# Statistics stage with four input buffers, weights prepared in its middle, and twiddles loaded on another queue and earlier

## The chip, the cores and the metric

The kernel runs on one core of a Trainium2 chip, as a single program. The metric is device time in microseconds: the median of three runs of the kernel before is 3172.54 us (3171.48 to 3176.75). One further execution was recorded by the hardware profiler; all rows below come from that one.

## The reference, cut to what matters

The input x is 32 images of 48 channels of 56 x 56 pixels, in f32. Three layers follow one another:

```
xn  = batchnorm(x; gamma1, beta1)            # mean and variance over images and pixels
qkv = 1x1 convolution of xn                  # 4 heads, windows of 49 tokens
x   = x + proj(softmax(q k^T * scale) v)     # 7x7 windows, 64 per image
x   = x + mlp(batchnorm(x; gamma2, beta2))   # 48 -> 192 -> 48, gelu
t   = tokens of x                            # 3136 tokens of 48 channels
t   = t + fourier_mixer(layernorm(t))        # 96 channels, DFT over the tokens, gated, inverse DFT
t   = t + ffn(layernorm(t))                  # values rounded to an fp8 (e5m2) and an fp16 format
```

Both batch norms take mean and variance over the whole batch, so nothing that uses the normalised x can begin before all of x has been read once.

## The kernel before, in words

Two images make a pair: image b of a pair lies on partitions 64b to 64b+47, so that a pair fills 96 of 128 partitions, and the other partitions are zeroed once. There are 16 pairs (PAIRS). The program is three blocks one after the other; each block has one instruction stream per engine, and all engines meet at the end of a block.

**Stage 1, statistics.** SyncE first adds the credits of all steps to their semaphores, then issues three loads (`weights`, `weights_to_prepare`, `constants`, L302 to L304), waits until GpSimd has zeroed the two input buffers `x_stats_in` (L315), and then loads pair after pair, two transfers of 588 KB for each (L311). The load of a pair waits until VectorE has finished the pair that lay in the same buffer (`xstat`, L369). VectorE begins with the preparation of weights: it waits for the three loads, adds a small constant to three variances (L336 to L338), casts weights to fp8 (L340 to L347), waits for GpSimd, which raises the variances to the power -1/2 (L320 to L322), and multiplies out scales and offsets (L350 to L363). Only then comes the loop over pairs: seven bn_stats for each pair (L369), and after the last pair the aggregation and a short chain between VectorE, TensorE and GpSimd that gives scale and bias of the first batch norm (bn_dve, bn_pe, bn_pool).

**Stage 2, attention.** It works on 128 groups (an image row of windows for a pair). GpSimd zeroes five buffers first (L420, L421: `x_group`, `x_residual`, `v`, `shifted`, `x_mid_group`), each adding one to the semaphore `s_init2`; SyncE, ScalarE and VectorE wait for all five. SyncE then loads for each group its pixels in window order (`x_group`, L409) and the same pixels for the residual (`x_residual`, L413). VectorE zeroes four PSUM banks (L678) and normalises the group (L641); TensorE, ScalarE and VectorE compute attention; GpSimd adds the residual and stores to `x_mid` in DRAM (L430, L434). At the end the statistics of the second batch norm are aggregated by the same short chain.

**Stage 3, MLP, Fourier mixer and feed-forward.** SyncE issues the loads of two tables of twiddle factors (`forward_twiddles`, L806, and `inverse_twiddles`, L807), waits until GpSimd has zeroed the chunk buffers `xmid_chunk` (L835), and then loads the chunks of `x_mid` (L787), all on its one queue. ScalarE applies the batch norm to a chunk (`mlp_in`, L842), and TensorE begins with the MLP (L987 is the helper that records all matmuls of this stage). The first pair's MLP uses no twiddles; they are read first by the second DFT. VectorE zeroes the eight PSUM banks (L1314) at the start.

Within a stage, order and overlap are set by hand: each engine's instruction stream has a fixed order, and semaphores (`step` objects with credits) say when an instruction may go.

Of the kernel before, what the change touches and what calls it, by code (L numbers as in the profile page):

```python
# [18 lines left out]
B, C, HH, WW = 32, 48, 56, 56  # L19
# [83 lines left out]
def build(nc, x, wpack, cpack, twiddles, out):  # L103
# [12 lines left out]
    with ctx:  # L116
# [3 lines left out]
        def sem(name):  # L120
            return ctx.enter_context(nc.semaphore(name))
# [3 lines left out]
        def step(name, per, credit):  # L125
            steps.append(Step(sem(name), per, credit))
            return steps[-1]
# [45 lines left out]

        s_w = sem("weights_loaded")
# [4 lines left out]
        s_pads = sem("pads_zeroed")  # L179
        s_x = [sem(f"x_loaded{e}") for e in range(2)]  # L180
# [5 lines left out]
        xstat = step("x_stats_done", 1, 2)  # L186
# [38 lines left out]
        s_init2 = sem("attention_buffers_zeroed")  # L225
        s_zero = sem("score_banks_zeroed")
# [63 lines left out]
        with ExitStack() as part:  # L290
            xb = sb("x_stats_in", [128, 2, N], at=part)
# [4 lines left out]
            @block.sync  # L296
            def _(sp):
                for s in steps:
                    sp.sem_inc(s.sem, s.per * s.credit)
                for s in out_st:  # L300
                    sp.sem_inc(s, 32)
                sp.dma_start(wsb[:, :], wpack[:, 0:W_N]).then_inc(s_w, 16)  # L302
                sp.dma_start(psb[:, :], wpack[:, W_N:W_N + P_N]).then_inc(s_w, 16)
                sp.dma_start(csb[:, :], cpack).then_inc(s_w, 16)  # L304
                sp.wait_ge(s_pads, 1)
                with sp.Fori(0, PAIRS // 2) as j:
                    for e in range(2):

                        sp.wait_ge(xstat.sem, xstat.done(2 * j + e - 2))
                        for b in range(2):  # L310
                            sp.dma_start(xb[64 * b:64 * b + C, e, :], x_pair[2 * j + e, b]).then_inc(s_x[e], 16)  # L311

            @block.gpsimd
            def _(pool):
                nc.gpsimd.memset(xb[:, :, :], 0.0).then_inc(s_pads, 1)  # L315
# [10 lines left out]
            def _(dve):  # L326
# [7 lines left out]

                dve.wait_ge(s_w, 48)
# [12 lines left out]

                dve.wait_ge(s_prep_pow, 3)
# [15 lines left out]
                with dve.Fori(0, PAIRS // 2) as j:  # L365
                    for e in range(2):
                        dve.wait_ge(s_x[e], 32 * (j + 1))
                        for k in range(NCH):
                            ins = nc.vector.bn_stats(st[:, bass.ds(2 * j + e, 1), k, :],  # L369
                                                     xb[:, e, k * CH:(k + 1) * CH])  # L370
                        ins.then_inc(xstat.sem, 1)
# [9 lines left out]
        with ExitStack() as part:  # L381
# [19 lines left out]
            def _(sp):  # L401
                sp.wait_ge(s_init2, 5)
# [14 lines left out]
            def _(pool):  # L417

                for buf in (raw, res, v, p):
                    nc.gpsimd.memset(buf.ap(), 0.0).then_inc(s_init2, 1)  # L420
                nc.gpsimd.memset(xm.ap(), 0.0).then_inc(s_init2, 1)  # L421
                pool.wait_ge(s_init2, 5)
# [17 lines left out]
            def _(act):  # L440
# [55 lines left out]
                act.wait_ge(s_init2, 5)  # L496
# [129 lines left out]
            def _(dve):  # L626
# [49 lines left out]

                for n in range(4):
                    nc.vector.memset(bank[n][:, :], 0.0).then_inc(s_zero, 1)  # L678
                dve.wait_ge(s_init2, 5)
# [21 lines left out]
        with ExitStack() as part:  # L701
# [15 lines left out]
            f2 = sb("forward_twiddles", [128, K1, 2 * NJ], at=part)  # L717
            i2 = sb("inverse_twiddles", [128, NJ, NA], at=part)
            s_tw = sem("twiddles_loaded")
# [62 lines left out]
            def _(sp):  # L782
# [13 lines left out]
                def body(f, m, t):  # L796
# [9 lines left out]
                sp.dma_start(f2[:, :, :].rearrange("p k j -> p (k j)"), twiddles[:, 0:TW_F2]).then_inc(s_tw, 16)  # L806
                sp.dma_start(i2[:, :, :].rearrange("p k j -> p (k j)"), twiddles[:, TW_F2:TW_F2 + TW_I2])\  # L807
                    .then_inc(s_tw, 16)
# [643 lines left out]
```

## Time and profile before

| what | value |
|---|---|
| median of three runs | 3172.54 us |
| profiled execution, its own time | 3180.14 us |
| its span, first to last instruction | 3178.5 us |
| TensorE (matmul) busy | 2722.8 us, 86% |
| TensorE weight loads busy | 1894.4 us, 60% |
| VectorE busy | 2050.2 us, 65% |
| ScalarE busy | 2067.8 us, 65% |
| GpSimd busy | 481.4 us, 15% |
| mean DMA rate over the span | 39 GB/s |
| mean granted clock of TensorE | 0.977 |

A busy share is an average over stages with different limits: the first stage uses nearly no TensorE, the second and third are dense on it. Times below are microseconds from the start of the span. "Granted clock" is the share of TensorE's full speed (2.4 GHz) that the throttle granted, so 0.50 is the lower level of 1.2 GHz. The "DMA share" is the mean busy share of the 16 DMA engines; in a short window it can come out a little over 1.

### The profile page before, as it was taken

To read this page: it belongs to the slowest core of one execution; us is meant where nothing else is said; L and a number is where in the kernel's file an instruction comes from. 1 tells how busy PE (TensorE), PEld (TensorE's weight loads), DVE (VectorE), ACT (ScalarE), POOL (GpSimd) and SP (SyncE) were. 2 spreads that over 40 slices of the span, in tenths; PEclk is the share of its full clock that TensorE was granted. 3 is DMA by queue.
4 is the path that set the end of the run, shared out by engine and by line. 5 is a ranking of instruction groups with operands and counts; after the bars stand their busy time and mean duration, and the time that the engine had idled before them with its cause. 6 is when DMAs were issued, how large, how long until landed. Compare 5 with 4: busy or idle time off the path is not lost.

```text
span 3178.5 us, 134827 instructions
## 1 busy us (share of the span) xinstructions
PE 2722.8 (86%) x56872; PEld 1894.4 (60%) x56872; DVE 2050.2 (65%) x3862; ACT 2067.8 (65%) x4353; POOL 481.4 (15%) x625
## 2 busy tenths in 40 slices
PE   0069999999999688999898999989998999999987
PEld 0057777777777555664664655646646556566464
DVE  2468888888888634646657557466475574674665
ACT  0057777777777556757658667577586585775764
POOL 3022222222222200001011011010010110100101
PEclk9999999999999899999999999999999999999997
DMA  6922222222222200001011010010010100100001
GB/s 114 148 47 66 65 63 66 65 63 66 65 63 66 88 17 17 13 22 32 4 31 29 5 32 16 19 32 12 23 32 2 33 21 13 32 15 20 21 6 28
DMA packets 146430, 124.87 MB, mean 39 GB/s; under 512 B 106064, under 2 KB 139856, under 8 KB 144336
## 3 DMA queue, kind: packets, MB, share of 16 engines
q1 hardware_dynamic: 137936, 101.19, 14.6%
q0 software_dynamic: 8192, 19.28, 1.8%
q8 instruction: 234, 3.83, 0.5%
q14 instruction: 68, 0.56, 0.1%
HBM read 81.86 MB, written 38.54 MB: 38 GB/s over the span
## 4 chain that ended last, share of the span: by engine, by line
PE 39%; ACT 11%; DVE 10%; issue 4%; DMA 0%; DVEq 0%; POOL 0%; POOLq 0%; ACTq 0%; SPq 0%
PE bank L987 39%; ACT gate_t L877 4%; ACT var_rstd L862 3%; DVE gate_t L1212 2%; DVE ffn_hidden L1248 2%; DVE gate_u L1208 2%; ACT gate_u L886 1%; DVE gated L1222 1%; DVE ffn_y L1244 1%; ACT squares L854 1%; ACT var_rstd L865 1%; ACT mlp_in L842 1%; DVE tokens_front L1237 1%; DVE mixer_tokens L1188 1%; ACT mixer_out L896 1%
## 5 line engine op out<-in xcount | busy, mean ns | idle before, releaser
L823 POOL TENSOR_TENSOR out_chunk<-tokens_tail,ffn_o 128x448 f32<-128x448 f32 x112 | 116.3, 1039 | 1845.3 <-DVE ffn_o L1253 1845.3
L631 DVE TENSOR_REDUCE max<-bank 113x16 f32<-113x784 f32 x256 | 248.0, 969 | 64.6 <-PE bank L545 64.6
L987 PE MATMUL bank<-mlp_in,weights 64*128 64x448 f32 (+1 forms) x672 | 227.4, 596 | 64.8 <-DVE tokens_front L1237 25.9
L634 DVE TENSOR_TENSOR shifted<-bank,max 113x784 f32<-113x784 f32 x256 | 249.8, 976 | 32.8
L987 PEld LDWEIGHTS bank<-forward_twiddles,dft 128*96 128x96 f32 x1600 | 198.2, 168 | 113.7 <-DVE gate_t L1212 62.4
L470 ACT ACTIVATE probsT<-bank 113x392 f32<-113x392 f32 x512 | 228.4, 507 | 53.5 <-PE bank L561 53.5
L987 PE MATMUL bank<-forward_twiddles,dft 128*96 128x128 f32 x1600 | 219.8, 281 | 31.3 <-DVE gate_t L1212 22.4
L877 ACT ACTIVATE gate_t<-bank,weights 96x256 f32<-96x256 f32 (+1 forms) x416 | 207.6, 552 | 49.9 <-PE bank L987 49.9
L1266 DVE SCALAR_TENSOR_TENSOR tokens_tail<-bank,bn_offset_col,tokens_tail 128x490 f32<-128x490 f32 (+1 forms) x112 | 76.4, 683 | 242.6 <-PE bank L987 242.6
L987 PE MATMUL bank<-wa,mixer_tokens 128*49 128x96 f32 x4096 | 191.9, 261 | 43.5 <-DVE mixer_tokens L1188 43.5
L545 PE MATMUL bank<-k,q 64*49 64x98 f32 x8192 | 202.7, 247 | 26.1 <-issue 25.4
L987 PEld LDWEIGHTS bank<-wa,mixer_tokens 128*49 128x49 f32 x4096 | 188.7, 134 | 55.1 <-DVE mixer_tokens L1188 55.1
L854 ACT ACTIVATE squares<-bank 128x448 f32<-128x448 f32 x224 | 120.1, 536 | 155.8 <-PE bank L987 155.8
L987 PE MATMUL bank<-squares,constants 128*128 128x448 f32 x448 | 206.0, 548 | 17.2 <-ACT var_rstd L862 17.1
L545 PEld LDWEIGHTS bank<-k,q 64*49 64x49 f32 x8192 | 180.1, 121 | 67.4 <-issue 67.3
L430 POOL TENSOR_TENSOR x_mid_group<-proj_out,x_residual 128x392 f32<-128x392 f32 x128 | 129.6, 1012 | 551.8 <-DVE proj_out L655 549.9
L965 ACT COPY dft<-bank 128x500 f32<-128x500 f32 x64 | 34.4, 537 | 272.5 <-PE bank L987 270.6
L848 ACT ACTIVATE mlp_hidden<-bank 128x448 f32<-128x448 f32 x336 | 167.8, 556 | 61.8 <-PE bank L987 61.5
L1208 DVE SCALAR_TENSOR_TENSOR gate_u<-bank,weights,gate_t 96x256 f32<-96x256 f32 (+1 forms) x208 | 97.3, 468 | 169.6 <-ACT gate_t L877 168.3
L987 PE MATMUL bank<-mlp_hidden,weights 128*64 128x448 f32 (+1 forms) x672 | 204.3, 559 | 0.0
L987 PE MATMUL bank<-constants,mixer_in 113*64 113x50 f32 x6144 | 201.2, 223 | 0.7 <-ACT mixer_in L959 0.7
L561 PE MATMUL bank<-constants,shifted 49*128 49x49 f32 x4096 | 180.2, 227 | 16.7 <-DVE shifted L634 2.0
(118 smaller groups left out, 5880.1 us busy)
## 6 DMA issues: line engine op xcount, KB each, us to landing
x_stats_in<-x_dram SPq DMA_DIRECT2D x32, 588.0 KB, 10.3
x_group<-x_dram SPq DMA_DIRECT2D x256, 73.5 KB, 2.6
x_residual<-x_dram SPq DMA_DIRECT2D x256, 73.5 KB, 1.9
x_mid<-x_mid_group POOLq DMA_DIRECT2D x256, 73.5 KB, 2.1
xmid_chunk<-x_mid SPq DMA_DIRECT2D x224, 84.0 KB, 2.1
out_dram<-out_chunk SPq DMA_DIRECT2D x224, 84.0 KB, 1.9
forward_twiddles<-twiddles_dram SPq DMA_DIRECT2D x1, 1600.0 KB, 6.6
inverse_twiddles<-twiddles_dram SPq DMA_DIRECT2D x1, 1568.0 KB, 10.7
```

The source lines that it names most:

```text
L430: nc.gpsimd.tensor_tensor(xm[:, o, :], xt[:, o, :], res[:, e, :], ALU.add)\
L470: nc.scalar.activation(pt[PROW, e, :, h2, b, :, :], T[h2][PROW, 0:2 * W4 * WT].rearrange("p (r w t) -> p r w t", r=2, w=W4), ACT.Exp, scal ...
L545: ins = nc.tensor.matmul(psum[64 * h2:64 * h2 + WT, 2 * b + r, n * 2 * WT:(n + 1) * 2 * WT], q[own, e, b, n, h2, :], k[own, e, b, n, :, :] ...
L561: ins = nc.tensor.transpose(T[h2][:, at:at + WT], p[rows, b, r, n, :, :].rearrange("p s t -> p (s t)"), c("ident", rows)[:, rows])
L631: nc.vector.tensor_reduce(top, src, AX.X, ALU.max).then_inc(mxs.sem, 1)
L634: nc.vector.tensor_tensor(p[PROW, b, :, :, :, 0:WT].rearrange("p r w s t -> p r (w s) t"), src, top.unsqueeze(3).to_broadcast([64 + WT, 2, ...
L823: nc.gpsimd.tensor_tensor(ob[:, k % 2, :], xb[:, tok], o16[:, k % 2, :], ALU.add)\
L848: nc.scalar.activation(hid[:, k % 2, j, :], bank_of["up", HB * k + j][:, 0:CH], ACT.Gelu)\
L854: nc.scalar.activation(sq[:, n % (LAG + 1), :], bank_of["xc" + ln, n][:, 0:CH], ACT.Square)\
L877: nc.scalar.activation(tr[:, n % TR, j, 0:cnt * NJ].rearrange("p (k f) -> p k f", f=NJ), xr[:, :, 0, :], ACT.Identity, bias=w(bi, slice(0, ...
L987: return nc.tensor.matmul(dst, lhs, rhs, start=start, stop=stop)
L1208: nc.vector.scalar_tensor_tensor(tile(ur, j), xi, col, tile(tr, j), ALU.mult, ALU.add)\
```

## The change

Three places are changed.

In stage 1 the buffer `x_stats_in` holds four pairs, each with a semaphore of its own for zeroing and for loading. VectorE zeroes buffer 0, GpSimd buffers 1 to 3. SyncE issues the loads of pairs 0 and 1 first, then the three weight loads, then pairs 2 and 3, then adds the credits, and then loads pairs 4 to 15, each when the pair four before it is done. VectorE does the statistics of pairs 0 and 1, the first half of the preparation, the statistics of pairs 2 to 7, the second half of the preparation, and the statistics of pairs 8 to 15. The loops over pairs are written out.

In stage 2 SyncE waits for the zeroing of `x_group` and `x_residual` only (a semaphore for each). VectorE zeroes `x_group` and `shifted` ahead of the PSUM banks; GpSimd zeroes `x_residual`, `v` and `x_mid_group`. The other engines wait for `v`, `x_mid_group` and `shifted`.

The two twiddle tables get space of their own for the whole program, and ScalarE issues their loads at the start of stage 2, behind its table load; stage 3 no longer issues them.

```diff
+        f2 = sb("forward_twiddles", [128, K1, 2 * NJ])
+        i2 = sb("inverse_twiddles", [128, NJ, NA])
+        s_tw = sem("twiddles_loaded")
-        s_pads = sem("pads_zeroed")
-        s_x = [sem(f"x_loaded{e}") for e in range(2)]
+        s_pads = [sem(f"pads_zeroed{e}") for e in range(4)]
+        s_x = [sem(f"x_loaded{e}") for e in range(4)]
-        xstat = step("x_stats_done", 1, 2)
+        xstat = step("x_stats_done", 1, 4)
+        s_raw0 = sem("x_group_zeroed")
+        s_res0 = sem("x_residual_zeroed")
...
-            xb = sb("x_stats_in", [128, 2, N], at=part)
+            xb = sb("x_stats_in", [128, 4, N], at=part)
             @block.sync
             def _(sp):
+                def load(i):
+                    for b in range(2):
+                        sp.dma_start(xb[64 * b:64 * b + C, i % 4, :], x_pair[i, b]).then_inc(s_x[i % 4], 16)
+
+                for i in range(4):
+                    sp.wait_ge(s_pads[i], 1)
+                    load(i)
+                    if i == 1:
+                        sp.dma_start(wsb[:, :], wpack[:, 0:W_N]).then_inc(s_w, 16)
+                        sp.dma_start(psb[:, :], wpack[:, W_N:W_N + P_N]).then_inc(s_w, 16)
+                        sp.dma_start(csb[:, :], cpack).then_inc(s_w, 16)
                 for s in steps:
                     sp.sem_inc(s.sem, s.per * s.credit)
                 for s in out_st:
                     sp.sem_inc(s, 32)
-                sp.dma_start(wsb[:, :], wpack[:, 0:W_N]).then_inc(s_w, 16)
-                sp.dma_start(psb[:, :], wpack[:, W_N:W_N + P_N]).then_inc(s_w, 16)
-                sp.dma_start(csb[:, :], cpack).then_inc(s_w, 16)
-                sp.wait_ge(s_pads, 1)
-                with sp.Fori(0, PAIRS // 2) as j:
-                    for e in range(2):
-
-                        sp.wait_ge(xstat.sem, xstat.done(2 * j + e - 2))
-                        for b in range(2):
-                            sp.dma_start(xb[64 * b:64 * b + C, e, :], x_pair[2 * j + e, b]).then_inc(s_x[e], 16)
+                for i in range(4, PAIRS):
+                    sp.wait_ge(xstat.sem, xstat.done(i - 4))
+                    load(i)
...
-                nc.gpsimd.memset(xb[:, :, :], 0.0).then_inc(s_pads, 1)
+                for e in range(1, 4):
+                    nc.gpsimd.memset(xb[:, e, :], 0.0).then_inc(s_pads[e], 1)
...
+                def stats(i):
+                    dve.wait_ge(s_x[i % 4], 32 * (i // 4 + 1))
+                    for k in range(NCH):
+                        ins = nc.vector.bn_stats(st[:, i, k, :], xb[:, i % 4, k * CH:(k + 1) * CH])
+                    ins.then_inc(xstat.sem, 1)
+
+                nc.vector.memset(xb[:, 0, :], 0.0).then_inc(s_pads[0], 1)
+                stats(0)
+                stats(1)
                 dve.wait_ge(s_w, 48)
...
+                for i in range(2, 8):
+                    stats(i)
                 dve.wait_ge(s_prep_pow, 3)
...
-                with dve.Fori(0, PAIRS // 2) as j:
...
+                for i in range(8, PAIRS):
+                    stats(i)
...
-                sp.wait_ge(s_init2, 5)
+                sp.wait_ge(s_raw0, 1)
+                sp.wait_ge(s_res0, 1)
...
-                for buf in (raw, res, v, p):
+                nc.gpsimd.memset(res.ap(), 0.0).then_inc(s_res0, 1)
+                for buf in (v, xm):
                     nc.gpsimd.memset(buf.ap(), 0.0).then_inc(s_init2, 1)
-                nc.gpsimd.memset(xm.ap(), 0.0).then_inc(s_init2, 1)
-                pool.wait_ge(s_init2, 5)
+                pool.wait_ge(s_init2, 3)
...
                 act.preload_act_table_set("natural_log_exp_and_others")
-                act.wait_ge(s_init2, 5)
+                act.dma_start(f2[:, :, :].rearrange("p k j -> p (k j)"), twiddles[:, 0:TW_F2]).then_inc(s_tw, 16)
+                act.dma_start(i2[:, :, :].rearrange("p k j -> p (k j)"), twiddles[:, TW_F2:TW_F2 + TW_I2])\
+                    .then_inc(s_tw, 16)
+                act.wait_ge(s_init2, 3)
...
+                nc.vector.memset(raw.ap(), 0.0).then_inc(s_raw0, 1)
+                nc.vector.memset(p.ap(), 0.0).then_inc(s_init2, 1)
                 for n in range(4):
                     nc.vector.memset(bank[n][:, :], 0.0).then_inc(s_zero, 1)
-                dve.wait_ge(s_init2, 5)
+                dve.wait_ge(s_init2, 3)
...
-            f2 = sb("forward_twiddles", [128, K1, 2 * NJ], at=part)
-            i2 = sb("inverse_twiddles", [128, NJ, NA], at=part)
-            s_tw = sem("twiddles_loaded")
...
-                sp.dma_start(f2[:, :, :].rearrange("p k j -> p (k j)"), twiddles[:, 0:TW_F2]).then_inc(s_tw, 16)
-                sp.dma_start(i2[:, :, :].rearrange("p k j -> p (k j)"), twiddles[:, TW_F2:TW_F2 + TW_I2])\
-                    .then_inc(s_tw, 16)
                 sp.wait_ge(s_init3, 1)
```

## Rows read from the trace of the kernel before

**Rows 1.** Windows by stage: stretch, length, busy of five engines, clock, DMA share, GB/s.
```profile
0.00:169.00 169.00, 1.15 (x4) 1.00 (x4) 69.91 (x145) 0.00 (x0) 30.39 (x10) 1.00 0.74 123
...
1099.20:1112.00 12.80, 0.08 (x2) 0.11 (x2) 3.88 (x8) 1.05 (x2) 1.96 (x1) 0.50 0.92 319
```

**Rows 2.** Timeline of stage 1: start, length, engine, line, operation, idle before and releaser.
```profile
0.88 5.32 POOL L315 MEMSET x_stats_in<- 128x6272 f32 x1 [0.29 <-POOLq L1445]
4.76 0.40 SPq L302 DMA_DIRECT2D weights<-weights_dram  x1
...
14.65 15.68 POOL L320 TENSOR_TENSOR bn_scale<-bn_scale,minus_half 128x96 f32<-128x96 f32 x1 [8.33 <-DVE bn_scale_col L338]
...
38.96 0.26 DVE L350 TENSOR_TENSOR bn_scale<-bn_scale,weights_to_prepare 128x96 f32<-128x96 f32 x1 [22.54 <-POOL bn_scale_col L322]
...
42.69 7.47 DVE L369 BATCH_NORM_STATS2 x_stats<-x_stats_in 128x448 f32 x14 [0.36 <-DVE bn_offset_col L363]
...
65.08 3.79 DVE L369 BATCH_NORM_STATS2 x_stats<-x_stats_in 128x448 f32 x7 [4.01 <-DMA x_stats_in<-x_dram]
...
158.11 3.79 DVE L369 BATCH_NORM_STATS2 x_stats<-x_stats_in 128x448 f32 x7 [3.40 <-DMA x_stats_in<-x_dram]
161.93 3.19 DVE L198 BATCH_NORM_AGGREGATE mean_var<-x_stats 128x2 f32<-128x672 f32 x1
```

**Rows 3.** Windows of stage 1, columns as in rows 1.
```profile
4.00:6.00 2.00, 0.00 (x0) 0.00 (x0) 0.00 (x0) 0.00 (x0) 2.00 (x1) 1.00 0.20 20
14.00:23.00 9.00, 0.00 (x0) 0.00 (x0) 2.04 (x11) 0.00 (x0) 8.35 (x1) 1.00 1.00 181
23.00:47.00 24.00, 0.00 (x0) 0.00 (x0) 7.27 (x22) 0.00 (x0) 15.85 (x3) 1.00 0.00 1
81.00:120.00 39.00, 0.00 (x0) 0.00 (x0) 19.24 (x36) 0.00 (x0) 0.00 (x0) 1.00 0.98 155
```

**Rows 4.** DMA issues of the page: transfer, queue, count, KB each, median us to landing.
```profile
xmid_chunk<-x_mid SPq DMA_DIRECT2D x224, 84.0 KB, 2.1
inverse_twiddles<-twiddles_dram SPq DMA_DIRECT2D x1, 1568.0 KB, 10.7
```

**Rows 5.** Timeline of the start of stage 2, columns as in rows 2.
```profile
169.13 1.28 ACT L495 ACT_TABLE_LOAD   x1 [169.13 <-PEq L290]
...
169.32 2.11 DVE L678 MEMSET bank<- 128x512 f32 x4 [0.68 <-PEq L290]
169.82 1.40 POOL L420 MEMSET x_residual<- 128x1568 f32 x1
171.17 1.80 POOL L420 MEMSET v<- 128x2048 f32 x1
...
174.66 0.75 POOL L421 MEMSET x_mid_group<- 128x784 f32 x1
176.04 1.52 SPq L409 DMA_DIRECT2D x_group<-x_dram  x2
...
179.83 0.63 DVE L641 TENSOR_SCALAR xn_group<-x_group,bn_scale,bn_bias 128x392 f32<-128x392 f32 x1 [8.40 <-issue]
```

**Rows 6.** Timeline of the start of stage 3, columns as in rows 2.
```profile
1099.24 0.37 SPq L806 DMA_DIRECT2D forward_twiddles<-twiddles_dram  x1
...
1099.43 4.27 DVE L1314 MEMSET bank<- 128x512 f32 x8 [0.67 <-PEq L381]
1099.67 0.42 SPq L807 DMA_DIRECT2D inverse_twiddles<-twiddles_dram  x1
1101.23 4.61 SPq L787 DMA_DIRECT2D xmid_chunk<-x_mid  x10
1110.95 1.41 ACT L842 ACTIVATE mlp_in<-xmid_chunk,bn_bias,bn_scale 128x448 f32<-128x448 f32 x2 [23.87 <-DMA xmid_chunk<-x_mid]
```

**Rows 7.** Windows around TensorE's start in stage 3, columns as in rows 1.
```profile
1112.00:1115.00 3.00, 3.00 (x6) 0.92 (x6) 0.00 (x0) 2.62 (x4) 0.00 (x0) 0.50 0.03 8
1115.00:1120.00 5.00, 4.28 (x15) 1.51 (x16) 0.21 (x1) 3.36 (x6) 0.00 (x0) 0.99 0.00 0
```

More of the change, by code:

```diff
@@ L363, in _ @@
                 link(nc.vector.tensor_tensor(c2o[:, :], w("bn2b"), c2o[:, :], ALU.subtract))
-                with dve.Fori(0, PAIRS // 2) as j:
[L366 to L371, printed above, removed]
+                for i in range(8, PAIRS):
+                    stats(i)
                 dve.wait_ge(xstat.sem, xstat.done(PAIRS - 1))
```

## The prediction

> **What bounds the kernel now.** I read the windows by stage first, then the timeline of each stage's start, then finer windows of the first stage. The change touches the first 180 us and some 13 us around 1100 us, so the dense attention and MLP loops are left out: what is won or lost at a stage's start moves all that follows, since all engines meet at each stage's end.
>
> In stage 1 the reader is to see that VectorE has 69.9 us of work in 169 us while the DMA engines are busy 0.74 of the time [rows 1]. From 65 us on VectorE does a pair in 3.79 us and then waits about 4 us for the next; from 65.08 to 158.11 us lie 12 such periods, 7.75 us each [rows 2]. Meanwhile the DMA share is 0.98 at 155 GB/s [rows 3]: the transfers set the pace there, and VectorE is half idle. But from 23 to 47 us the DMA share is 0.00 [rows 3]. Both buffers are full then, and VectorE can't empty them: it stands in the preparation, 22.5 us of it waiting for GpSimd's powers, and its first statistics begin at 42.69 [rows 2]. So the stage is a saturated stream with a hole of 24 us.
>
> Stage 2 begins at 169.13 us, but its first normalisation at 179.83, that is 10.7 us later: GpSimd's zeroing ends at 174.66 + 0.75 = 175.41, SyncE's first load goes at 176.04, and 3.79 us later its data are used [rows 5]. Stage 3 begins at 1099.24 and its first ScalarE work at 1110.95, which waited for a chunk of x_mid issued at 1101.23 [rows 6]. The median time of such a load is 2.1 us [rows 4]; here the two twiddle loads stand ahead of it on the same queue, and the DMA share is 0.92 throughout [rows 1].
>
> **Stage 1, the hole.** With four buffers SyncE queues pairs 0 and 1, the weights, and pairs 2 and 3 before it needs VectorE at all. Pair 4 needs the statistics of pair 0. At the steady pace pair 0 is complete some 8 us after its first byte and its statistics 3.8 us later, about 17 us into the run; SyncE's credits, which before filled at most the 3.9 us from 0.88 to 4.76 [rows 2], are then done. The queue is filled for four pairs, until beyond 35 us, so it does not run dry, and later each load is issued with three pairs still ahead of it. The hole closes: 24.0 us.
>
> First byte: before, the weights are issued at 4.76 [rows 2], and a share of 0.20 in the 2 us up to 6 puts the first byte at 5.6 [rows 3], 0.84 later. Now VectorE zeroes 3136 columns first. No row shows VectorE zeroing SBUF; its nearest is PSUM, 2.11 us for 4 x 512 columns [rows 5], 1.03 ns a column, so 3.2 us from about 0.9. First byte at 4.1 + 0.84 = 5.0: 0.6 us won. Ends: half that zeroing time wins 2.2 us; if VectorE has to wait for GpSimd's first buffer (half of 5.32 us [rows 2]) the start is 2.0 us later than before.
>
> Pace: the first two pairs ran at 181 GB/s, share 1.00, the later ones at 155, share 0.98 [rows 3]. In pair times that is 7.75 x 155/181 = 6.64 us against 7.75. With a queue that is never empty I take 155/0.98, 7.6 us, for all 16 pairs, as the long steady stretch is the nearest row: the 14 later pairs win 14 x 0.15 = 2.1, the first two lose 2 x 0.96 = 1.9. The weights' own transfer is in both versions. Sum for stage 1: -24.0 - 0.6 - 0.2 = -24.8. Ends: 155 unchanged for all pairs and the late start, -24.0 + 2.2 + 2.0 = -19.8; 181 for all, -24.0 - 0.6 - 15.5 = -40.1.
>
> The Trainium skill's page "SBUF — State Buffer", section "Can I just issue two DMAs to hit both halves?", says that a transfer to partitions 0 to 63 or 64 to 127 reaches half of the ports, and that two such transfers in flight gain 6% only. By it more queued pairs can give 7.75/1.06 = 7.31 us a pair at best, stage 1 would win 29.5 and not 40.1; the row with 181 against 155 GB/s, 17%, is beyond that rule, so it does not shut out the faster end.
>
> **The moved preparation.** Its first half (2.04 us of VectorE [rows 3]) and second half (38.96 to 42.33, 3.4 us [rows 2]) now lie between statistics, where VectorE has 7.6 - 3.8 = 3.8 us to spare in every pair: cost nothing. The weights come two pairs later, about 15 us, so GpSimd's powers, 14.65 to 38.85 before [rows 2], run from about 30 to 54. VectorE asks for them behind pair 7, whose data come at 5.0 + 8 x 7.6 = 66 us plus what the weights take of the stream, at most 9 us (first byte 5.6, powers begun at 14.65). That is a cover of 12 to 21 us; if it went, each us late would hold the statistics of pair 8 and all behind them, up to that many us. The written-out loops cost nothing for the same spare time. The added waits for zeroed buffers hold only SyncE; the last, for GpSimd's third piece at 0.88 + 8.0 = 8.9, has only credits and pair 3 behind it, needed tens of us later. The end of the stage, from the last statistics to 169.13, is as before.
>
> **Stage 2, fewer waits against twiddles.** With nothing in the way: GpSimd's `x_residual` takes 1.40, VectorE's `x_group` 784 x 1.03 = 0.8; SyncE goes 0.63 behind the zeroing as before, at 2.0 after the stage's start, and data are used 3.79 later, at 5.8. VectorE is zeroing until 0.2 + 0.8 + 2.1 + 2.1 = 5.2, GpSimd until 1.40 + 1.80 + 0.75 = 4.0 [rows 5], so neither is later. That wins 10.7 - 5.8 = 4.9.
>
> But ScalarE issues the twiddles at about 0.2 (1.5 if the table load of 1.28 goes first [rows 5]), ahead of SyncE. No row shows two such queues at once. The nearest is stage 3, where loads issued 2 us behind the twiddles were used 11.7 us after the twiddles' issue [rows 6], that is after they had landed (1099.67 + 10.7 [rows 4, 6]). I take this: 0.2 + 11.7 = 11.9 against 10.7, a loss of 1.2; with the late issue 2.5. Ends: +2.5 to -4.9. ScalarE's two issues themselves cost nothing: it has no other work before TensorE's first product, which needs the first normalisation.
>
> The Trainium skill, "DMA: Bandwidth & Descriptors", section "Queues, rings and completion order", says that each engine takes turns between queues by packets, so a small load on another queue need not wait for all of a large one. By it the start would lie between the two ends; no run here shows it yet.
>
> **Stage 3.** SyncE still waits for `xmid_chunk` and issues at 1101.23. With 0.42 for the second half's issue and 2.1 to landing [rows 4, 6] and some 0.2 to start, ScalarE begins at about 1104.0 and not 1110.95: 7.0 won. VectorE's eight banks end at 1103.70 [rows 6], so TensorE, 0.9 us behind ScalarE, is not held. It restarts at the lower clock level (0.50, then 0.99 from 1115 [rows 7]); I expect the same 3 us of it, shifted. Ends: 6.0, if it stays slow a little longer, to 7.3. The twiddles are needed only a whole pair later, so nothing waits for them.
>
> **Sum** against the profiled execution: -24.8 + 1.2 - 7.0 = -30.6, 3180.14 - 30.6 = 3149.5. That execution lies 7.6 us above the median of the runs, so 3141.9 is forecast for the median.
>
> **Rivals.**
> A, the deep queue keeps the pace of the first two pairs, 181 GB/s: stage 1 wins 40.1, the time is 3172.5 - 45.9 = 3126.6. For it: that row, with two pairs queued [rows 3]. Against: the long stretch also had at least one pair queued at share 0.98. (By the skill's 6% it would be 3137.)
> B, the first group loads pass the twiddles on their own queue: stage 2 wins 4.9 and the time is 3172.5 - 24.8 - 4.9 - 7.0 = 3135.8. For it: separate queues. Against: the twiddles alone fill the engines at share 0.92.
> C, slower than before: four pairs open at once slow each other, as their transfers press on the same SBUF partitions. It decides from 7.6 + 30.6/16 = 9.5 us a pair on; at 10 us a pair (120 GB/s) the time is 3180.3. Against: the share is already 0.98 with fewer, and the stretch with two full pairs was the faster one.
> D, the hole only moves: loads 2 and 3, behind the weights, or SyncE's credits leave the queue dry for as long. Then 3172.5 - 0.8 + 1.2 - 7.0 = 3165.9.
>
> **Chances.** Forecast 0.54, A 0.22, B 0.14, D 0.06, C 0.04. Some 0.2% (6.3 us) is what can be told from no change; D lies on that edge. So faster 0.92, same 0.04, slower 0.04. The range: the fast ends together, -40.1 - 4.9 - 7.3 = -52.3, give 3120; the slow ends, -19.8 + 2.5 - 6.0 = -23.3, give 3149. With the 5 us that the runs spread, 3118 to 3154; D and C stay outside.
>
> **What would show it.** In the profile after: a DMA share near 1 from 5 us until the last pair, with no stretch at 0.00; VectorE waiting about 3.8 us before each pair, and none at the powers; the aggregation at about 137 us; the first normalisation 11 to 12 us behind the second stage's start, `x_group` landing only with the twiddles; the first `mlp_in` about 4.8 us behind the third stage's start. The prediction is wrong if pairs take under 7 or over 8 us, if the queue runs dry, or if the powers hold VectorE.

## The result, and the profile after

The changed kernel took 3139.36 us (median of four runs, 3119.96 to 3146.9) against 3174.22 us for the kernel before, timed beside it: a ratio of 0.9881, 95% interval 0.9834 to 0.9927, clear of the 0.2% that can be told from no change. The forecast was 3141.9 us, with a range of 3118 to 3154. Its profiled execution took 3142.37 us with a span of 3140.7; before, 3178.5, so 37.8 us less.

The first stage after, as a timeline (start, length, engine, line, operation, idle before and releaser):

```profile
0.88 8.01 POOL L325 MEMSET x_stats_in<- 128x3136 f32 x3 [0.29 <-POOLq L1461]
1.61 2.67 DVE L351 MEMSET x_stats_in<- 128x3136 f32 x1 [1.61 <-PEq L1461]
4.31 2.10 SPq L305 DMA_DIRECT2D x_stats_in<-x_dram  x4
...
14.93 3.79 DVE L348 BATCH_NORM_STATS2 x_stats<-x_stats_in 128x6 f32<-128x448 f32 x7 [10.64 <-DMA x_stats_in<-x_dram]
...
27.99 15.68 POOL L330 TENSOR_TENSOR bn_scale<-bn_scale,minus_half 128x96 f32<-128x96 f32 x1 [18.99 <-DVE bn_scale_col L357]
...
41.91 3.79 DVE L348 BATCH_NORM_STATS2 x_stats<-x_stats_in 128x6 f32<-128x448 f32 x7 [3.42 <-DMA x_stats_in<-x_dram]
...
51.64 0.54 POOL L332 TENSOR_TENSOR bn_scale_col<-bn_scale_col,minus_half 128x1 f32<-128x1 f32 x1
...
75.09 0.24 DVE L371 TENSOR_TENSOR bn_scale<-bn_scale,weights_to_prepare 128x96 f32<-128x96 f32 x1
...
127.92 3.78 DVE L348 BATCH_NORM_STATS2 x_stats<-x_stats_in 128x6 f32<-128x448 f32 x7 [3.04 <-DMA x_stats_in<-x_dram]
131.73 3.19 DVE L201 BATCH_NORM_AGGREGATE mean_var<-x_stats 128x2 f32<-128x672 f32 x1
```

The first statistics begin at 14.93 us, not 42.69 [rows 2]. The powers on GpSimd end at 52.2 (51.64 and 0.54) and VectorE uses them at 75.09 without a wait. From pair 3 (41.91) to pair 15 (127.92) lie 12 periods of 7.17 us, where they were 7.75. The aggregation begins at 131.73, 30.2 us sooner.

The DMA engines in that stage, as windows (stretch, length, busy time of five engines, clock, DMA share, GB/s):

```profile
5.00:20.00 15.00, 0.00 (x0) 0.00 (x0) 3.79 (x7) 0.00 (x0) 4.00 (x3) 1.00 1.00 162
20.00:27.00 7.00, 0.00 (x0) 0.00 (x0) 3.78 (x7) 0.00 (x0) 0.00 (x0) 1.00 1.06 281
27.00:60.00 33.00, 0.00 (x0) 0.00 (x0) 17.04 (x39) 0.00 (x0) 24.20 (x3) 1.00 1.02 167
60.00:128.00 68.00, 0.00 (x0) 0.00 (x0) 37.15 (x78) 0.00 (x0) 0.00 (x0) 1.00 0.96 161
```

No stretch at 0.00 is left [against rows 3]; the window at 281 GB/s holds the weights, which go to all partitions.

The starts of stages 2 and 3 after, in one timeline:

```profile
138.95 1.28 ACT L512 ACT_TABLE_LOAD   x1 [138.95 <-PEq L295]
138.98 0.39 ACTq L513 DMA_DIRECT2D forward_twiddles<-twiddles_dram  x1
139.18 0.71 DVE L697 MEMSET x_group<- 128x784 f32 x1 [0.73 <-PEq L295]
139.40 0.45 ACTq L514 DMA_DIRECT2D inverse_twiddles<-twiddles_dram  x1
...
141.05 1.54 SPq L426 DMA_DIRECT2D x_group<-x_dram  x2
...
150.74 0.63 DVE L661 TENSOR_SCALAR xn_group<-x_group,bn_scale,bn_bias 128x392 f32<-128x392 f32 x1 [6.50 <-issue]
...
1068.43 1.96 POOL L851 MEMSET xmid_chunk<- 128x2240 f32 x1 [1.08 <-POOLq L397]
...
1070.42 19.32 SPq L806 DMA_DIRECT2D xmid_chunk<-x_mid  x14
1072.94 0.76 ACT L858 ACTIVATE mlp_in<-xmid_chunk,bn_bias,bn_scale 128x448 f32<-128x448 f32 x1 [16.27 <-DMA xmid_chunk<-x_mid]
```

Stage 2 starts at 138.95, as before 7.2 us behind the start of the aggregation; its first group load is issued 2.1 us later and not 6.9, yet its first normalisation comes 11.8 us after the start, 10.7 before [rows 5]. Stage 3 starts at 1068.43 and ScalarE 4.5 us later, 11.7 before [rows 6].

So the 37.8 us are, stretch by stretch: aggregation 30.2 sooner; start of stage 2 to first normalisation 1.1 longer; from there to stage 3 917.7 against 919.4, 1.7 shorter; start of stage 3 to the first `mlp_in` 7.2 shorter; the rest 2067.8 against 2067.6, 0.2 longer.

### The profile page after: what moved, and what is told of

Its sections match the earlier page's. It is cut to its first block, busy times and chain, and to the rows that moved or that the text cites. A ratio compares the mean times of both kernels' runs of the same rounds, so it can differ in the third digit from the quotient of the medians.

```text
span 3140.7 us, 134598 instructions
## 1 busy us (share of the span) xinstructions
PE 2717.5 (87%) x56872; PEld 1889.3 (60%) x56872; DVE 2055.5 (65%) x3865; ACT 2067.4 (66%) x4353; POOL 481.6 (15%) x625
## 4 chain that ended last, share of the span: by engine, by line
PE 40%; ACT 12%; DVE 10%; issue 4%; DVEq 0%; POOL 0%; DMA 0%; POOLq 0%; ACTq 0%; SPq 0%
PE bank L1003 40%; ACT gate_t L893 4%; ACT var_rstd L878 3%; DVE gate_t L1228 2%; DVE ffn_hidden L1264 2%; ACT gate_u L902 2%; DVE gate_u L1224 2%; DVE gated L1238 2%; ACT squares L870 1%; DVE ffn_y L1260 1%; ACT var_rstd L881 1%; ACT mlp_in L858 1%; DVE tokens_front L1253 1%; ACT ffn_y L920 1%; DVE mixer_tokens L1204 1%
## 5 line engine op out<-in xcount | busy, mean ns | idle before, releaser
L447 POOL TENSOR_TENSOR x_mid_group<-proj_out,x_residual 128x392 f32<-128x392 f32 x128 | 129.7, 1013 | 553.5 <-DVE proj_out L675 551.6
## 6 DMA issues: line engine op xcount, KB each, us to landing
inverse_twiddles<-twiddles_dram ACTq DMA_DIRECT2D x1, 1568.0 KB, 10.6
```

Source lines behind the costliest of these rows:

```text
L447: nc.gpsimd.tensor_tensor(xm[:, o, :], xt[:, o, :], res[:, e, :], ALU.add)\
```

## The experiments

Theories to tell apart: the three places add up, each by its own mechanism (the hole; the twiddles in front of the group loads; the twiddles in front of the chunk loads). Against it: that the deep queue, not the order, closed the hole; that something other than the twiddles holds the first normalisation; and, for the pace of the pairs, that it depends on the depth of the queue, on the execution, or on the partitions that a transfer reaches.

**e1, stage 1 alone.** The waits and twiddles of the later stages are as before:

```diff
-                sp.wait_ge(s_raw0, 1)
-                sp.wait_ge(s_res0, 1)
+                sp.wait_ge(s_init2, 5)
...
+                sp.dma_start(f2[:, :, :].rearrange("p k j -> p (k j)"), twiddles[:, 0:TW_F2]).then_inc(s_tw, 16)
...
                 sp.wait_ge(s_init3, 1)
```

> Only the first stage's part of the change; the waits at the start of the attention stage and the twiddle loads at the start of the third stage are as before. Theory (the stages' gains add up): the aggregation of the statistics lies at about 131.7 us as in the changed kernel (161.9 before), first normalisation 10.7 us after the second stage's start, first mlp_in 11.7 us after the third stage's start, so the time is about 30 us under before, about 3143 us. Rival (the third stage's gain is partly a matter of clock, and not of the loads): the start times are those, but the total is nearer the changed kernel's, within 3 us of it.

Measured: 3153.59 us, ratio 0.993 (0.9905 to 0.9956), a gain of 20 us and not 30. The starts are as the theory has them: first normalisation 10.4 us after its stage's start, `mlp_in` at 1082.10, 11.5 us after 1070.62. The profiled span is 3149.4, 29.1 us under that of before; but that execution of before lies 7.6 us above its median, and the expectation had set a difference of two profiles against medians. The aggregation lies at 134.1, not 131.7: the same first stage does not take the same time in each execution, and e12 is on that. The rival wanted a time within 3 us of the changed kernel's; this one is 14 us above it, but the intervals overlap, so the times alone do not exclude it.

**e2, twiddles back in stage 3**, all else as changed.

```diff
-                act.dma_start(f2[:, :, :].rearrange("p k j -> p (k j)"), twiddles[:, 0:TW_F2]).then_inc(s_tw, 16)
...
+                sp.dma_start(f2[:, :, :].rearrange("p k j -> p (k j)"), twiddles[:, 0:TW_F2]).then_inc(s_tw, 16)
...
                 sp.wait_ge(s_init3, 1)
```

> First stage and waits as changed, twiddles loaded at the start of the third stage as before. Theory (the twiddles hold the first group loads in the second stage): without them the first normalisation is 5.8 us after the stage's start and not 11.8, so the attention stage begins 4.9 us sooner than before; first mlp_in 11.7 us after the third stage's start; in all about 6 us won in one place and 7 us lost in the other against the changed kernel, so within 3 us of it. Rival (something else holds the first normalisation, as the zeroing on VectorE or a cold start of the loads): it stays at 10 to 12 us, and the time is 7 us above the changed kernel.

Measured: 3147.97 us (0.9914, 0.9897 to 0.993). The starts of its stages 2 and 3, as a timeline:

```profile
145.95 1.28 ACT L512 ACT_TABLE_LOAD   x1 [145.95 <-PEq L295]
151.76 0.63 DVE L658 TENSOR_SCALAR xn_group<-x_group,bn_scale,bn_bias 128x392 f32<-128x392 f32 x1 [0.51 <-issue]
...
1071.18 1.97 POOL L851 MEMSET xmid_chunk<- 128x2240 f32 x1 [1.08 <-POOLq L397]
...
1082.96 1.41 ACT L858 ACTIVATE mlp_in<-xmid_chunk,bn_bias,bn_scale 128x448 f32<-128x448 f32 x2 [24.08 <-DMA xmid_chunk<-x_mid]
```

The first normalisation is 5.8 us after the start, the unhindered end of the prediction's sum, so the twiddles are what holds it in the changed kernel; the price is 11.8 us to the first `mlp_in`. The time missed its expectation: it is 8.6 us above the changed kernel's and not within 3, though only 4.3 above that of e12. Its profiled execution had its aggregation 7 us later than the first one of the changed kernel, at 138.7.

**e3, twiddles after ScalarE's first group.**

```diff
                 group(0, 0, before=False)
+                act.dma_start(f2[:, :, :].rearrange("p k j -> p (k j)"), twiddles[:, 0:TW_F2]).then_inc(s_tw, 16)
+                act.dma_start(i2[:, :, :].rearrange("p k j -> p (k j)"), twiddles[:, TW_F2:TW_F2 + TW_I2])\
+                    .then_inc(s_tw, 16)
                 with act.Fori(0, GROUPS // 2 - 2) as j:
```

> As changed, but ScalarE issues the twiddle loads after its work on the first group, not at the start of the attention stage. Theory: the first normalisation is 5.8 us after the stage's start, and the group loads that now share the engines with the twiddles have two groups (some 15 us) of lead, so nothing stalls; first mlp_in 4.5 us after the third stage's start; some 5 to 6 us under the changed kernel. Rival (the loads of groups 2 and 3 are held up as the first ones were): VectorE waits for x_group at the third or fourth normalisation for 3 to 6 us, and the time is that of the changed kernel.

Measured: 3141.49 us (0.9899, 0.9879 to 0.9918), the time of the changed kernel. The first normalisation does come after 5.85 us, but from the fourth to the fifth lie 13.2 us, 8.7 in the changed kernel. The rival's number was right and its mechanism was not: VectorE does not wait for x_group. TensorE stands still, and then runs at the lower clock. The timeline of that stretch:

```profile
158.81 0.46 PE L581 MATMUL bank<-constants,shifted 49*128 49x49 f32 x8
...
162.11 0.67 PE L581 MATMUL bank<-constants,shifted 49*128 49x49 f32 x8 [2.85 <-issue]
162.70 0.95 PEld L539 LDWEIGHTS bank<-xn_group,weights 64*64 64x64 f32 x16
162.70 1.58 PE L539 MATMUL bank<-xn_group,weights 64*64 64x196 f32 x16
```

And its windows (columns as above):

```profile
155.00:160.00 5.00, 3.96 (x156) 3.13 (x152) 3.41 (x4) 3.15 (x7) 0.00 (x0) 1.00 0.81 259
160.00:165.00 5.00, 2.89 (x42) 2.08 (x44) 1.41 (x3) 1.53 (x4) 0.00 (x0) 0.63 0.96 406
165.00:170.00 5.00, 5.00 (x119) 4.10 (x119) 1.74 (x3) 3.09 (x7) 1.01 (x1) 0.68 0.05 14
```

"issue" says that TensorE waited 2.85 us for nothing that the profile names, while the twiddles filled the DMA engines (share 0.96). The profile lists a DMA queue for instructions, and it shows one packet of it between 159 and 160 us, as TensorE stops. In e8 TensorE stops at the same matmuls for 3.14 us beside the same loads, again with one such packet at the start of the gap. Instructions held up behind the twiddles would look like this; that is an inference and was not tested.

**e4, twiddles alone**, on the kernel before.

```diff
+                act.dma_start(f2[:, :, :].rearrange("p k j -> p (k j)"), twiddles[:, 0:TW_F2]).then_inc(s_tw, 16)
+                act.dma_start(i2[:, :, :].rearrange("p k j -> p (k j)"), twiddles[:, TW_F2:TW_F2 + TW_I2])\
+                    .then_inc(s_tw, 16)
                 act.wait_ge(s_init2, 5)
```

> Kernel before, with the twiddle loads alone moved to ScalarE at the start of the attention stage, its old waits kept. Theory: the group loads are issued 6.9 us after the stage's start, when some 60% of the twiddles are through; they land with the twiddles, first normalisation at 11.5 to 12 us against 10.7; first mlp_in 4.5 us after the third stage's start, 7 us sooner; so 5 to 7 us under before. Rival (the loads of the old place cost nothing, as something else is late next): the time is that of before within 2 us.

Measured: 3169.07 us, 0.9987 (0.9977 to 0.9997), 4 us under before, a little less than the 5 to 7 expected. First normalisation 11.2 us after its stage's start (174.70 against 163.51); from the start of stage 3 to the end 2072.9 us against 2079.3. So in the profiles this move wins about 6 us and gives 0.5 back. This kernel's first stage is that of before, and its aggregation lies at 156.3, not at 161.9.

**e5, two buffers, and e6, eight buffers**, with the order of the changed kernel.

```diff
-            xb = sb("x_stats_in", [128, 4, N], at=part)
+            xb = sb("x_stats_in", [128, 2, N], at=part)
...
-                for i in range(4, PAIRS):
-                    sp.wait_ge(xstat.sem, xstat.done(i - 4))
+                for i in range(2, PAIRS):
+                    sp.wait_ge(xstat.sem, xstat.done(i - 2))
```

> As changed, but with two input buffers in the first stage: the new order (pairs 0 and 1, weights, preparation between statistics) without the deep queue. Theory (the hole goes by the order, the faster pace by the depth of the queue): pairs at 7.75 us as before, no hole, aggregation at about 139 to 141 us. Rival 1 (depth does nothing for the pace, the pace just varies): 7.1 us a pair, aggregation at about 132 us. Rival 2 (the hole is closed by the depth): a new hole of several us behind the weights, aggregation beyond 145 us.

> As changed, but with eight input buffers. Theory (a deeper queue lets the engines drift apart and so share the partitions better): under 7.1 us a pair, 6.6 or less, aggregation at about 124 to 128 us. Rival (the queue of the changed kernel is never empty, more depth adds nothing): 7.0 to 7.2 us a pair, aggregation within 3 us of 131.7.

Measured: 3147.92 us (0.9905, 0.9887 to 0.9922) with two, 3143.11 us (0.9905, 0.9878 to 0.9932) with eight; aggregation at 138.1 and 128.7. The window 40 to 110 us, columns as above, with two buffers:

```profile
40.00:110.00 70.00, 0.00 (x0) 0.00 (x0) 36.92 (x76) 0.00 (x0) 13.20 (x3) 1.00 1.01 158
```

With four, the changed kernel:

```profile
40.00:110.00 70.00, 0.00 (x0) 0.00 (x0) 39.95 (x82) 0.00 (x0) 12.19 (x3) 1.00 1.02 169
```

With eight:

```profile
40.00:110.00 70.00, 0.00 (x0) 0.00 (x0) 40.71 (x83) 0.00 (x0) 12.24 (x3) 1.00 1.01 174
```

And, for the next experiment, e7 with its two queues:

```profile
40.00:110.00 70.00, 0.00 (x0) 0.00 (x0) 46.53 (x101) 0.00 (x0) 24.20 (x3) 1.00 1.02 181
```

With two buffers there is no hole either: the order closed it, and rival 2 of e5 falls. That the depth of the queue sets the pace is not shown: the four-buffer executions alone lie between 154 and 175 GB/s (e12), so both 158 and 174 are within what four buffers give. In time for a pair these are 7.67 us with two and 6.88 with eight, against 6.84 to 7.66 with four.

**e7, halves on two queues.**

```diff
+            @block.scalar
+            def _(act):
+                for i in range(PAIRS):
+                    if i < 4:
+                        act.wait_ge(s_pads[i], 1)
+                    else:
+                        act.wait_ge(xstat.sem, xstat.done(i - 4))
+                    act.dma_start(xb[64:64 + C, i % 4, :], x_pair[i, 1]).then_inc(s_x[i % 4], 16)
```

> As changed, but the half of each pair that goes to partitions 64 to 111 is issued by ScalarE on its own queue, the half for partitions 0 to 47 by SyncE. Theory (the pace is set by the halves: transfers to one half of the partitions press on each other, and engines that take turns between two queues work on both halves at once): well under 7.1 us a pair, 4.5 to 6, aggregation at 95 to 120 us, 12 to 35 us under the changed kernel. Rival (the pace is the engines' own for rows of this kind, or two transfers to the two halves gain 6% only): 6.7 to 7.2 us a pair, within 8 us of the changed kernel.

Measured: 3140.87 us (0.9881, 0.9863 to 0.9899), the changed kernel's time; aggregation at 124.8. The rate from 40 to 110 us is 181 GB/s, but that window mixes two things. The order suffered: the constants landed 35.1 us behind their issue, 20.1 in the changed kernel, as the weights on SyncE's queue now shared the engines with ScalarE's whole queue. Waits up to 60 us (who waited for whom, total, times, longest):

```profile
DVE bn_scale L363 <- DMA constants<-constants_dram: 17.6, 1, 17.6
```

VectorE stood 17.6 us for the weights, 0.8 us in the changed kernel. Later, when both queues hold pairs, the rate is higher. The window 80 to 110 us, columns as above, of e7:

```profile
80.00:110.00 30.00, 0.00 (x0) 0.00 (x0) 20.41 (x42) 0.00 (x0) 0.00 (x0) 1.00 1.01 201
```

Of e8, which issues the same loads:

```profile
80.00:110.00 30.00, 0.00 (x0) 0.00 (x0) 21.76 (x43) 0.00 (x0) 0.00 (x0) 1.00 1.02 216
```

And of e3, the fastest there of the executions on one queue, which lie between 156 and 183:

```profile
80.00:110.00 30.00, 0.00 (x0) 0.00 (x0) 18.37 (x35) 0.00 (x0) 0.00 (x0) 1.00 1.02 183
```

There e7 takes 6.0 us for a pair and e8 5.6, as the theory asked and less than the rival's 6.7 to 7.2. What missed is the stage as a whole: the late weights used up most of what the rate won.

**e8, e3 and e7 together**: ScalarE's loads of e7 and the twiddles of e3.

```diff
+                    act.dma_start(xb[64:64 + C, i % 4, :], x_pair[i, 1]).then_inc(s_x[i % 4], 16)
...
                 group(0, 0, before=False)
+                act.dma_start(f2[:, :, :].rearrange("p k j -> p (k j)"), twiddles[:, 0:TW_F2]).then_inc(s_tw, 16)
```

> Halves on two queues and the twiddles issued after ScalarE's first group. Theory: the gains of the two edits add up, 17 to 40 us under the changed kernel. Rival (neither does anything): the time of the changed kernel.

Measured: 3130.21 us (0.9853, 0.9827 to 0.9879); aggregation at 121.1, first normalisation after 5.6 us, again 12.3 us from the fourth to the fifth. Neither expectation was met: it is 9 us under the changed kernel and 13 under e12, less than the theory's least of 17.

**e9, twiddles behind the last pair**, on SyncE's queue in stage 1.

```diff
                 for i in range(4, PAIRS):
                     sp.wait_ge(xstat.sem, xstat.done(i - 4))
                     load(i)
+                sp.dma_start(f2[:, :, :].rearrange("p k j -> p (k j)"), twiddles[:, 0:TW_F2]).then_inc(s_tw, 16)
+                sp.dma_start(i2[:, :, :].rearrange("p k j -> p (k j)"), twiddles[:, TW_F2:TW_F2 + TW_I2])\
+                    .then_inc(s_tw, 16)
```

> As changed, but SyncE issues the twiddle loads in the first stage, on its own queue behind the last pair, so that they run while the scale and bias of the batch norm are worked out and the second stage's buffers are zeroed. Theory (the engines are idle for some 14 us there and the twiddles take 10): first normalisation 5.8 us after the second stage's start and not 11.8, no stall later in the attention stage, first mlp_in 4.5 us after the third stage's start; about 6 us under the changed kernel, 2 to 10 with the spread of the first stage's pace. Rival (the twiddles still run when the group loads are issued, or hold up the last pair): first normalisation at 8 to 12 us, or the aggregation later; the time of the changed kernel.

Measured: 3137.53 us (0.9876, 0.9851 to 0.99), 6 us under the changed kernel timed beside it (e12), though the intervals overlap. Its second stage:

```profile
141.38 1.28 ACT L515 ACT_TABLE_LOAD   x1 [141.38 <-PEq L295]
...
143.48 1.54 SPq L429 DMA_DIRECT2D x_group<-x_dram  x2
...
146.99 0.63 DVE L661 TENSOR_SCALAR xn_group<-x_group,bn_scale,bn_bias 128x392 f32<-128x392 f32 x1 [0.32 <-issue]
```

First normalisation after 5.6 us, the fourth to the fifth 8.3 us: the twiddles run where the engines were idle, and nothing stalls. The theory holds in the trace of the second stage. The aggregation, at 134.2, is 4.4 us later than in e12 but within the 129.3 to 138.7 of that stage (e12), so a hold-up of the last pair, the rival, is neither shown nor excluded.

**e10, x over all 128 partitions.** The statistics need no pairs: 1536 rows (a channel of an image each) are 12 tiles of 128. The tiles repeat their channels every third, so three aggregates (mean, and variance plus squared mean) are averaged by three matmuls.

```diff
+    x_rows = x.rearrange("b c h w -> (b c) (h w)").rearrange("(t p) n -> t p n", p=128)
...
-                    for b in range(2):
-                        sp.dma_start(xb[64 * b:64 * b + C, i % 4, :], x_pair[i, b]).then_inc(s_x[i % 4], 16)
+                    sp.dma_start(xb[:, i % 4, :], x_rows[i]).then_inc(s_x[i % 4], 16)
...
+            for r in range(3):
+                ins = nc.tensor.matmul(bank[0][:, 0:2], c("cls")[:, 128 * r:128 * r + 128], mv3[:, r, :],
+                                       start=r == 0, stop=r == 2)
```

> As changed, but the first stage reads x as 12 tiles of 128 rows (a row is a channel of an image) over all 128 partitions, one transfer each, and not as 16 pairs over two times 48 partitions; the statistics of the tiles are joined by channel with three matmuls in place of one, and no buffer is zeroed. Same bytes. Theory (the pace of the pairs comes from the partitions that a transfer reaches, not from the engines or from DRAM): rates as the twiddles had, 300 to 400 GB/s, 4 to 5.3 us a tile, aggregation at 60 to 80 us and the time 50 to 70 us under the changed kernel. Rival (155 to 180 GB/s is what loads from x give, whatever the partitions): 9 to 10 us a tile, aggregation at 125 to 132 us.

Measured: 3070.39 us, ratio 0.9676 (0.9657 to 0.9694), 106 us under before. The same bytes, in windows:

```profile
5.00:30.00 25.00, 0.00 (x0) 0.00 (x0) 20.28 (x45) 0.00 (x0) 14.02 (x1) 1.00 1.01 427
30.00:62.00 32.00, 0.00 (x0) 0.00 (x0) 31.41 (x66) 0.00 (x0) 10.18 (x3) 1.00 0.69 292
```

That is 427 GB/s at the same share of 1.0. The share does not tell a good rate from a poor one. From 30 us on VectorE is the bound (31.4 of 32 us), with 84 statistics instructions where there were 112. The aggregation begins at 60.2, and the four runs lie within 4 us (3069.93 to 3073.51). Both rate and gain are beyond the theory's ranges: 427 GB/s, and 73 us under the changed kernel timed beside it (e12). A little of that is not the rate, as the first load goes out at 0.9 us with no buffer to zero, and not at 4.3.

The edit also makes the transfers larger (1568 KB and not 588) and gives them 128 rows and not 48. Size is not the cause: in the kernel before, the weights, 377 and 744 KB to 128 partitions, ran at 390 to 420 GB/s with the loads of x queued behind them (windows, columns as above):

```profile
7.00:8.00 1.00, 0.00 (x0) 0.00 (x0) 0.00 (x0) 0.00 (x0) 0.00 (x0) 1.00 1.05 412
8.00:9.00 1.00, 0.00 (x0) 0.00 (x0) 0.00 (x0) 0.00 (x0) 0.00 (x0) 1.00 0.95 390
9.00:10.00 1.00, 0.00 (x0) 0.00 (x0) 0.00 (x0) 0.00 (x0) 0.00 (x0) 1.00 1.07 420
```

No run separates the number of rows from the partitions that they reach.

**e11, e9 and e10 together**, the best kernel of the study.

```diff
+                    sp.dma_start(xb[:, i % 4, :], x_rows[i]).then_inc(s_x[i % 4], 16)
...
+                sp.dma_start(f2[:, :, :].rearrange("p k j -> p (k j)"), twiddles[:, 0:TW_F2]).then_inc(s_tw, 16)
```

> Both edits: x read over all 128 partitions, and the twiddles on SyncE's queue behind the last tile. Theory: the two gains add up, 55 to 75 us under the changed kernel. Rival (with a faster first stage VectorE or the weights' preparation on GpSimd sets its end): aggregation beyond 80 us, 20 to 50 us under the changed kernel.

Measured: 3066.16 us, ratio 0.9659 (0.9641 to 0.9677), 3065.51 to 3067.18. It beats both kernels; the two gains add up, to 77 us under e12, 2 more than expected. Aggregation at 60.3, first normalisation 5.6 us after the stage's start. VectorE waits 9.3 us in all for x, three times, as the view of `x_stats_in` has it (who waited, us, times):

```profile
  DVE x_stats L378: 9.3, 3
```

**e12, the changed kernel again**, unaltered.

> The changed kernel once more, unaltered. Theory (the pace of the first stage's transfers differs from one execution to the next): the times spread by 15 us or more, and this profile's pairs run at another pace than the 7.1 us of the first profile, the aggregation then off from 131.7 us by what the pace makes of 16 pairs. Rival (the spread comes from TensorE's clock in the later stages): aggregation within 1 us of 131.7, and the difference in the third stage.

Measured: 3143.63 us (0.9905, 0.9886 to 0.9924), and its four runs lie within 2 us, so the wide spread of the first four did not come back; the expectation of 15 us missed. Its aggregation is at 129.7, and its pairs take 6.85 us, so the rival (within 1 us of 131.7) falls too. Five executions with the same first stage have now been profiled: 131.7 (the first one), 134.1 (e1), 138.7 (e2), 129.3 (e3), 129.7 (e12), at 154 to 175 GB/s in the window 40 to 110. So the pace does differ from one execution to the next, by 9 us over the stage (6.84 to 7.66 us a pair); what makes it so is open. The first stage of before differs too, 161.9 and 156.3 (e4), at 7.75 and 7.58 us a pair. The run at 3119.96 has no profile, and its cause stays open too.

## Why the prediction was right, and where it was off

- **The hole**: right. 24 us of DMA share 0.00 are gone. The prediction gave it to the deep queue; e5 shows that the new order does it with two buffers as well.
- **First byte**: right, with two errors that cancel. VectorE's zeroing took 2.67 us and not 3.2 but began at 1.61 and not 0.9; SyncE issued at 4.31, forecast 4.1.
- **Pace**: the term that was mis-sized. Forecast 7.6 us a pair, measured 7.17 from pair 3 on. The aggregation came at 131.7, forecast about 137, and the stage won 30.2 us and not 24.8: between the rows taken as ends, 155 and 181 GB/s [rows 3]. But the pace is not a fixed size: the changed kernel's executions have 6.84 to 7.66 us a pair, and e12, the same kernel, lies at 6.85. That is under the 7 us that the prediction named as a sign of being wrong. The gain of 30.2 us also rests on one slow execution of before; set against e4's first stage it is 24.6. Rival A (181 throughout, 40 us) did not come, and its row was one execution's: in e4, with the same first stage, the first two pairs ran at 145 GB/s from 14 to 23 us. Eight buffers gave 174 (e6).
- **The two halves.** Two halves on two queues ran at 201 and 216 GB/s from 80 to 110 us (e7, e8), 10% and 18% above the fastest execution on one queue, and transfers to all 128 partitions ran at 427. The Trainium skill's rule that two transfers to the two halves gain 6% ("SBUF — State Buffer", "Can I just issue two DMAs to hit both halves?") is below what e7 and e8 show, and the measurement decides; the same section says that only one transfer over all 128 partitions reaches all ports, and e10 agrees.
- **Moved preparation**: right. Powers from 27.99 to 52.2, asked for at 75.09: 22.9 us of cover, a little more than the 12 to 21 forecast.
- **Stage 2**: right. First normalisation after 11.8 us, forecast 11.9. The twiddles were issued at once, not behind the table load, and landed with the group loads: the second twiddle load took 10.6 us from 139.40, to 150.0, and the first normalisation is at 150.74. The rule of taking turns between queues (the Trainium skill, "DMA: Bandwidth & Descriptors", "Queues, rings and completion order") did not let the group loads through sooner here, and the measurement decides. Rival B falls, and e2 and e9 measure what it wanted: 5.8 and 5.6 us where the twiddles are elsewhere.
- **Stage 3**: the start was right, 7.2 us won, forecast 7.0. That TensorE's low clock would last the same 3 us was wrong. Windows after:

```profile
1074.00:1083.00 9.00, 8.27 (x14) 2.71 (x14) 0.00 (x0) 6.02 (x10) 0.00 (x0) 0.50 0.15 44
1083.00:1090.00 7.00, 7.00 (x24) 2.32 (x24) 1.37 (x2) 3.22 (x7) 1.11 (x2) 0.93 0.09 26
```

It restarts at 1074.0 and stays at half clock for 9 us, where it was 3 us before [rows 7]. The edit does not decide which of the two it is. In e1, whose third stage begins as in the kernel before, it is 9 us:

```profile
1083.00:1092.00 9.00, 8.21 (x14) 2.74 (x14) 0.00 (x0) 5.80 (x10) 0.00 (x0) 0.50 0.03 8
```

In e5, whose third stage begins as in the changed kernel, it is 3 us:

```profile
1084.00:1087.00 3.00, 3.00 (x6) 0.84 (x6) 0.00 (x0) 2.60 (x4) 0.00 (x0) 0.50 0.41 117
1087.00:1092.00 5.00, 4.28 (x15) 1.46 (x16) 0.13 (x1) 3.36 (x6) 0.00 (x0) 0.97 0.00 0
```

The rest of the stage does not follow it: from `mlp_in` to the end it is 2067.8 us after and 2067.6 before, 2067.3 in e1 and 2069.9 in e5. Over the profiled kernels that stretch varies from 2067 to 2073 us, so a few us of the third stage are not to be read as an effect of an edit.
- **Rivals C and D** are excluded, C by the pace (at most 7.66 us a pair, where it decides from 9.5 on) and D by the share (no stretch at 0.00).

The sum was 30.6 us on the profiled execution and 37.8 were measured: 5.4 of the difference is stage 1, nearly all of it the pace, 0.2 stage 3's start, and 1.7 the attention stage, which no step of the prediction had; that is within the spread of the stretch, 917.0 to 920.9 us in the seven executions with the twiddles at its start. That the forecast of the median came within 3 us is partly luck, as the first stage alone moves by 9 us between executions of the same code.

## What to carry to other kernels

A DMA share of 1.0 says that the engines are occupied, not that they are fast: compare the GB/s beside it with the best rate of the same kernel (here the weights and twiddles, at over 280, against 154 to 183 for x on one queue), and ask how many rows the slow transfers have and which partitions they reach. That was worth 73 us here beyond the changed kernel (e10 against e12), whose first stage had won 30 in the profile. A large load moved off a stage's start should go where the engines are idle (behind the last load of the stage before), not to another queue at a moment when small loads are wanted.

## What the runs showed of the hardware that was not expected

Loads of 48 rows to a half of the partitions ran at 154 to 175 GB/s with the same code in different executions, and four runs of the kernel spread by 27 us, though four others (e12) by only 2; the loads over 128 partitions ran at 427 GB/s and the times within 4 us. A 3.2 MB load beside a running attention stage left TensorE standing for 2.85 us (e3) and 3.14 us (e8) for no cause that the profile names. Behind it the granted clock was 0.50 for about 6 us in e3 and 3 us in e8.
